# One loop of six iterations instead of a peeled and skewed one; the front's last steps reordered; column sums in pairs; idle matmuls in pauses

## The diff under test

Six things change.

1. TensorE's iteration is now `Fori(0, 6)` with all four squares and then all four multiplies, without `hint_back_edge`. No step is written out ahead of it or behind it. The other engines take both image groups in the same half step (`SEQUENCE` without the lag). The number of products is the same. The title that came with the change says that the loop's body lies in two blocks of the program.
2. The 18 column-sum matmuls are done in 9 pairs; the two of a pair write the upper and the lower 64 rows of the same bank. A pair waits for both batches.
3. The clears of banks move: one at the start instead of four, four (`C0` to `C3`) inside the front, none between the last sums and L634.
4. Three of the four `own_u` products, and their copies (now on ScalarE), come ahead of the last column sums. The Gram matrices of images 0 and 1 come earlier, and all four are copied before VectorE takes the maximum of the column sums.
5. Some bank assignments change to allow this.
6. Idle matmuls are added: 8 ahead of tile 3, 5, 4 and 3 in further pauses of the chain, 6 in the expert stage.

```diff
-FILL = {(0, 3): 11, (0, 9): 8}
+FILL = {(0, 3): 11, (1, 3): 5, (0, 9): 8, (1, 9): 4, (1, 12): 3}
+GELU_FILL = 6
...
-        PE_ORDER = ("E0 E1 E2 T0 E3 T1 Q0 T2 E4 T3 S0 Q1 E5 M0 M1 S1 T4 E6 S2 T5 M2 M3 Q2 E7 M4 M5 S3 T6 E8 S4 T7 M6 M7 "
-                    "Q3 E9 S5 T8 M8 M9 S6 T9 M10 M11 Q4 A0 M12 A1 M13 S7 A2 A3 V0 S8 V1 G0 G1 M14 M15 M16 M17 G2 G3").split()
+        PE_ORDER = ("E0 E1 E2 T0 W8 E3 T1 Q0 T2 E4 T3 S0 Q1 E5 S1 T4 E6 S2 T5 M0 Q2 M1 E7 S3 T6 E8 S4 T7 M2 "
+                    "Q3 M3 E9 S5 T8 S6 T9 M4 Q4 C0 C1 C2 A0 A1 M5 S7 A2 S8 G0 G1 C3 V0 A3 V1 M6 M7 G2 G3 U0 U1 U2 M8").split()
...
-        LAG = 1
-        SEQUENCE = []
-        for k in range(2 * ITERS + LAG):
-            SEQUENCE += [("I", t, k - t * LAG) for t in range(OT) if 0 <= k - t * LAG < 2 * ITERS]
+        SEQUENCE = [("I", t, k) for k in range(2 * ITERS) for t in range(OT)]
...
-            def sums(b):
-
-                pe.wait_ge(en_done, b + 1)
-                n = BATCH_UNITS[b]
-                mm(cs_bank[0:SUM_ROWS, 0:n * S], sel[b], ex[:, UNIT0[b]:UNIT0[b] + n, :].rearrange("p u n -> p (u n)"),
-                   start=(b == FIRST_SUM), stop=(b == LAST_SUM)).then_inc(cs_ps, 1)
+            def sums(pair):
+
+                pe.wait_ge(en_done, NG * (pair + 1))
+                for g, rows in enumerate(HALF_ROWS):
+                    b = NG * pair + g
+                    n = BATCH_UNITS[b]
+                    mm(cs_bank[rows, 0:n * S], sel[pair], ex[:, UNIT0[b]:UNIT0[b] + n, :].rearrange("p u n -> p (u n)"),
+                       start=(pair == 0), stop=(pair == PAIRS - 1)).then_inc(cs_ps, 1)
...
-            pe.wait_ge(at_sb, OWN)
-            clear(inv_bank[2])
-            pe.wait_ge(sub_done, len(BATCHES))
-            clear(inv_bank[3])
             pe.wait_ge(diag_done, 2)
             mm(spread_max[:, 0:2 * R], ones[0:R, :], diag[:, :, :].rearrange("p a n -> p (a n)"), start=True, stop=True)\
                 .then_inc(spread_ps, 1)
 
-            for i in range(2):
-                own_u(i)
+            own_u(OWN - 1)
...
+                    if j == 4:
+                        keep_busy(y_bank, GELU_FILL)
...
-            both(square, 0)
-            own_u(2)
-            both(multiply, 0)
-            both(square, 1)
-            own_u(3)
-            with nc.Fori(1, ITERS, 1, engines=[pe.engine], hint_back_edge=True):
-                both(square, 0)
-                both(multiply, 1)
-                both(multiply, 0)
-                both(square, 1)
-            both(multiply, 1)
+            with nc.Fori(0, ITERS, 1, engines=[pe.engine]):
+                for s in range(OWN):
+                    square(s)
+                for s in range(OWN):
+                    multiply(s)
```

More of the change, by code:

```diff
@@ L128 @@
 OWN_UNITS = OWN * NU
-SUM_ROWS = HU * len(BATCHES)
+PAIRS = len(BATCHES) // NG
+SUM_ROWS = 64 + HU * PAIRS
 SUM_COLS = max(BATCH_UNITS) * S
-FIRST_SUM, LAST_SUM = 0, len(BATCHES) - 1
 C_ID = 0
@@ L142 @@
 C_SEL = C_STACK + 64
-C_COLS = C_SEL + 2 * SUM_ROWS - HU
+C_COLS = C_SEL + 64 + HU * (PAIRS - 1)
 def build(nc, pat_own, pat_oth, w_tok, pos, b_tok, consts, wqk1, wv1, wproj1, bproj1, wqk2, bq2, bk2, wv2, bv2,
@@ L227, in build @@
         wcol = cst[0:R, C_W:C_W + 1]
-        sel = [cst[0:R, C_SEL + SUM_ROWS - (b + 1) * HU:C_SEL + 2 * SUM_ROWS - (b + 1) * HU] for b in range(len(BATCHES))]
+        sel = [cst[0:R, C_SEL + HU * (PAIRS - 1 - i):C_SEL + HU * (PAIRS - 1 - i) + 64] for i in range(PAIRS)]
         head = [cst[:, C_HEAD + h:C_HEAD + h + 1] for h in range(HU)]
@@ L273, in build @@
         emb_bank, qk_bank, tr_bank, sc_bank, cs_bank = bank[0:2], bank[2:4], bank[4], bank[5:7], bank[7]
[L274 to L280, removed]
+        at_bank = [tr_bank, emb_bank[1], tr_bank, tr_bank]
+        u_bank = [sc_bank[0], sc_bank[1], qk_bank[1], cs_bank]
+        inv_bank = [bank[0], bank[1], bank[4], qk_bank[0]]
+        spread_max = bank[4][:, 256:512]
         chain_bank = [bank[0:4], bank[4:8]]
@@ L373, in unit_view @@
             return b[0:R, 0:n * w].rearrange("p (a n) -> p a n", n=w)
-        PE_ORDER = ("E0 E1 E2 T0 E3 T1 Q0 T2 E4 T3 S0 Q1 E5 M0 M1 S1 T4 E6 S2 T5 M2 M3 Q2 E7 M4 M5 S3 T6 E8 S4 T7 M6 M7 "
-                    "Q3 E9 S5 T8 M8 M9 S6 T9 M10 M11 Q4 A0 M12 A1 M13 S7 A2 A3 V0 S8 V1 G0 G1 M14 M15 M16 M17 G2 G3").split()
+        PE_ORDER = ("E0 E1 E2 T0 W8 E3 T1 Q0 T2 E4 T3 S0 Q1 E5 S1 T4 E6 S2 T5 M0 Q2 M1 E7 S3 T6 E8 S4 T7 M2 "
+                    "Q3 M3 E9 S5 T8 S6 T9 M4 Q4 C0 C1 C2 A0 A1 M5 S7 A2 S8 G0 G1 C3 V0 A3 V1 M6 M7 G2 G3 U0 U1 U2 M8").split()
         DVE_ORDER = ("F0 F1 B0 F2 B1 F3 B2 B3 F4 S0 S1 B4 N0 N1 F5 S2 S3 B5 N2 N3 F6 S4 S5 B6 N4 N5 F7 S6 S7 B7 N6 N7 F8 S8 S9 "
-                     "B8 N8 N9 F9 S10 S11 B9 N10 N11 S12 S13 A0 N12 N13 S14 S15 N14 N15 S16 S17 N16 N17 G0 G1").split()
-        ACT_ORDER = ("T0 T1 Q0 T2 T3 X0 X1 Q1 T4 X2 X3 T5 X4 X5 Q2 T6 X6 X7 T7 X8 X9 Q3 T8 X10 X11 T9 X12 X13 Q4 A0 A1 X14 X15 "
-                     "A2 A3 V0 X16 X17 V1").split()
+                     "B8 N8 N9 F9 S10 S11 B9 N10 S12 S13 N11 A0 N12 N13 S14 S15 N14 S16 S17 G0 G1 N15 N16 N17").split()
+        ACT_ORDER = ("T0 T1 Q0 T2 T3 X0 X1 Q1 T4 X2 X3 T5 X4 X5 Q2 T6 X6 X7 T7 X8 X9 Q3 T8 X10 X11 T9 X12 X13 Q4 A0 X14 A1 "
+                     "X15 X16 A2 X17 V0 A3 V1 U0 U1 U2").split()
         POOL_ORDER = "R2 R3 R4 C0 N0 N1 R5 N2 N3 R6 N4 N5 R7 N6 N7 R8 N8 N9 R9 N10 N11 N12 N13 N14 N15 N16 N17".split()
-        LAG = 1
-        SEQUENCE = []
-        for k in range(2 * ITERS + LAG):
-            SEQUENCE += [("I", t, k - t * LAG) for t in range(OT) if 0 <= k - t * LAG < 2 * ITERS]
+        SEQUENCE = [("I", t, k) for k in range(2 * ITERS) for t in range(OT)]
         for k in range(11):
@@ L499, in _ @@
             pe.wait_ge(idle_ready, 1)
-            for b in (0, 1, 4, 5):
-                clear(bank[b])
+            clear(bank[0])
             def embed(i):
@@ L565, in scores, with clear_inverse @@
                     last.then_inc(sc_ps, 1)
-            def sums(b):
-                pe.wait_ge(en_done, b + 1)
-                n = BATCH_UNITS[b]
-                mm(cs_bank[0:SUM_ROWS, 0:n * S], sel[b], ex[:, UNIT0[b]:UNIT0[b] + n, :].rearrange("p u n -> p (u n)"),
-                   start=(b == FIRST_SUM), stop=(b == LAST_SUM)).then_inc(cs_ps, 1)
+            def sums(pair):
[5 more added lines that the diff above has]
+                       start=(pair == 0), stop=(pair == PAIRS - 1)).then_inc(cs_ps, 1)
+            def clear_inverse(s):
+                if s == 0:
+                    pe.wait_ge(h_done, TILES)
+                if s == 2:
+                    pe.wait_ge(xt_sb, TILES)
+                if s == 3:
+                    pe.wait_ge(qk_sb, QK_PIECES * len(CHUNKS))
+                clear(inv_bank[s])
             def own_at(s):
                 pe.wait_ge(an_done, 2)
[L577 to L582, removed]
+                if s >= 2:
+                    pe.wait_ge(at_sb, s if s == OWN - 1 else 1)
                 for t in range(NU):
-                    last = tr(at_bank[s % 2][0:S, t * R:(t + 1) * R], an[:, s, t, :], R)
+                    last = tr(at_bank[s][0:S, t * R:(t + 1) * R], an[:, s, t, :], R)
                 last.then_inc(at_ps, 1)
@@ L589, in own_v @@
                     pe.wait_ge(attn1_in, ATTN1_IN)
-                    pe.wait_ge(qk_sb, QK_PIECES * len(CHUNKS))
                 for i in range(PER):
@@ L601, in own_gram @@
                 pe.wait_ge(at_sb, s + 1)
-                if s == 0:
-                    clear(emb_bank[0])
-                if s == 1:
-                    pe.wait_ge(at_sb, OWN)
-                    clear(emb_bank[1])
                 if s >= 2:
@@ L613, in own_gram, with own_u @@
                 last.then_inc(gram_ps, 1)
[L615 to L619, removed]
+            def own_u(s):
+                if s < 2:
+                    pe.wait_ge(sub_done, len(BATCHES) - 1 + s)
+                if s % PER == 0:
+                    pe.wait_ge(v_sb, s // PER + 1)
                 for h in range(H):
                     p, rows = h // 2, slice(h % 2 * 64, h % 2 * 64 + S)
-                    last = mm(u_bank[i][rows, p * DH:(p + 1) * DH], at[:, s, h, :], vs[:, s, h * DH:(h + 1) * DH],
+                    last = mm(u_bank[s][rows, p * DH:(p + 1) * DH], at[:, s, h, :], vs[:, s, h * DH:(h + 1) * DH],
                               start=True, stop=True)
                 last.then_inc(u_ps, 1)
-            run(PE_ORDER, {"E": embed, "T": turn, "Q": qk, "S": scores, "M": sums, "A": own_at, "G": own_gram, "V": own_v})
-            pe.wait_ge(at_sb, OWN)
-            clear(inv_bank[2])
-            pe.wait_ge(sub_done, len(BATCHES))
-            clear(inv_bank[3])
+            run(PE_ORDER, {"W": lambda n: keep_busy(cs_bank, n), "E": embed, "T": turn, "Q": qk, "S": scores, "M": sums, "A": own_at, "G": own_gram, "V": own_v,
+                           "C": clear_inverse, "U": own_u})
             pe.wait_ge(diag_done, 2)
@@ L689, in chain @@
```

(53 more changed lines are left out.)

## The computation

```python
def vit(x):                                   # 32 images of 96x96x3
    h = patches(x) @ W + b                    # 36 patches, 768 -> 192
    h = concat([cls, h]) + pos                # 37 tokens
    # Nystrom attention: 12 heads of 16, 64 landmarks, tokens padded from 37 to 64
    q, k, v = split(layernorm(h) @ w_qkv.T)
    A = softmax(q @ k.T / 4)                  # attn1 = attn2 = attn3, since l = 1
    z = A.T / (max(col_sums of A) * max(row_sums of A))    # maxima over ALL images and heads
    for _ in range(6):
        xz = A @ z
        z = 0.25 * z @ (13 I - xz @ (15 I - xz @ (7 I - xz)))
    h = h + (A @ (z @ (A @ v))) @ w_proj.T + b_proj
    # then LN, self-attention, LN, a router over 8 experts (top 2), and all 8 experts with GELU
    return h
```

## Baseline

| | before |
|---|---|
| time, median of 3 runs | 200.29 us (199.01 to 201.76) |
| profiled execution, its own time | 200.34 us |
| span of its slowest core (core 7) | 198.5 us |
| spans of cores 0 to 7 | 193.6, 192.8, 191.1, 197.3, 194.8, 195.0, 194.7, 198.5 us |
| granted clock of cores 0 to 7 | 0.973, 0.971, 0.971, 0.956, 0.942, 0.964, 0.945, 0.940 |
| PE / DVE / ACT / POOL busy, core 7 | 178.6 / 96.1 / 73.8 / 48.6 us |

### One profiled run, no edit

How to read it: one execution, slowest core, us unless ns; L and a number is a source line. 1 busy time by engine, 2 the same in 40 slices (tenths; PEclk the granted TensorE clock), 3 DMA queues, 4 the chain that set the end, 5 groups by cost and what they waited for, 6 DMA issues and landing times. The chain is left out here.

```text
span 198.5 us, 6331 instructions; the slowest of 8 cores (191.1 to 198.5 us)
## 1 busy us (share of the span) xinstructions
PE 178.6 (90%) x2700; PEld 154.7 (78%) x2700; DVE 96.1 (48%) x339; ACT 73.8 (37%) x201; POOL 48.6 (24%) x97
## 2 busy tenths in 40 slices
PE   7786999999999999996699987999966899999992
PEld 6365997978797676785699977977855899999981
DVE  0043165783958829676347535581254343333321
ACT  2000447245374385020223431813447523333321
POOL 8052132242322303324346425200040000000000
PEclk9997599999999999999969999755899999999999
DMA  5999999991000000000000028943000000000000
GB/s 100 249 270 318 272 250 325 291 334 43 0 2 0 3 0 0 7 3 3 3 0 0 0 59 218 377 156 148 3 0 5 0 3 2 3 0 3 3 0 23
DMA packets 8029, 17.25 MB, mean 87 GB/s; under 512 B 1724, under 2 KB 4296, under 8 KB 8008
## 3 DMA queue, kind: packets, MB, share of 16 engines
q1 hardware_dynamic: 7892, 16.90, 28.8%
q10 hardware_dynamic: 116, 0.06, 0.1%
HBM read 16.84 MB, written 0.11 MB: 85 GB/s over the span
## 5 line engine op out<-in xcount | busy, mean ns | idle before, releaser
L975 ACT ACTIVATE ht_sb<-ps,b1t_sb 128x148 f32<-128x148 f32 x48 | 15.7, 381 | 20.2 <-PE ps L797 17.1
L1216 DVE TENSOR_TENSOR ht_sb<-ht_sb,cb_sb 128x148 f32<-128x148 f32 x48 | 13.4, 312 | 20.0 <-ACT ht_sb L975 19.7
L797 PE MATMUL ps<-xm_sb,w1t_sb 64*128 64x148 f32 x288 | 20.7, 292 | 1.6 <-ACT ht_sb L975 1.6
L797 PEld LDWEIGHTS ps<-xm_sb,w1t_sb 64*128 64x128 f32 x288 | 18.7, 187 | 3.2 <-ACT ht_sb L975 1.8
L813 PE MATMUL ps<-ht_sb,w2t_sb 128*64 128x148 f32 x288 | 19.9, 291 | 0.0
L515 PE MATMUL ps<-wtok_sb,pt_oth_sb 128*126 128x192 f32 x96 | 17.8, 336 | 2.2 <-DMA pt_oth_sb<-pat_oth 2.2
L1281 POOL TENSOR_TENSOR v_sb<-x_sb,cst_sb 128x228 f32<-128x228 f32 x24 | 14.5, 626 | 19.3 <-PE ps L648 19.1
L813 PEld LDWEIGHTS ps<-ht_sb,w2t_sb 128*64 128x64 f32 x288 | 17.9, 137 | 0.9 <-issue 0.9
L515 PEld LDWEIGHTS ps<-wtok_sb,pt_oth_sb 128*126 128x126 f32 x96 | 16.2, 194 | 2.7 <-DMA pt_oth_sb<-pat_oth 2.6
L1247 POOL TENSOR_TENSOR ex_sb<-ex_sb,rz_sb 114x304 f32<-114x304 f32 (+1 forms) x18 | 11.5, 639 | 26.1 <-DVE rz_sb L1039 26.1
L851 ACT ACTIVATE x_sb<-ps 128x228 f32<-128x228 f32 x24 | 8.7, 361 | 21.5 <-PE ps L648 20.5
(11 more groups left out here) (161 smaller groups left out, 286.1 us busy)
## 6 DMA issues: line engine op xcount, KB each, us to landing
w1t_sb<-w SPq DMA_DIRECT2D x8, 576.0 KB, 11.3
w2t_sb<-w SPq DMA_DIRECT2D x8, 576.0 KB, 5.4
pt_oth_sb<-pat_oth SPq DMA_DIRECT2D x8, 378.0 KB, 9.7
wqk_sb<-wqk SPq DMA_DIRECT2D x4, 192.0 KB, 8.3
wtok_sb<-w_tok SPq DMA_DIRECT2D x3, 192.0 KB, 3.7
pickt_sb<-pick SPq DMA_DIRECT2D x1, 512.0 KB
wv_sb<-wv SPq DMA_DIRECT2D x4, 72.0 KB
wproj_sb<-wproj SPq DMA_DIRECT2D x1, 288.0 KB
```

What stands on the lines that cost most here:

```text
L797: last = mm(h_bank[hidden_bank(j + i)][:, 0:MC], w1t[rows, e, f // 2, c, :], xm[rows, c, :], start=(c == 0), stop=(c == KC - 1))
L975: nc.scalar.activation(ht[:, j % RING, :], h_bank[hidden_bank(j)][:, 0:MC], ACT.Gelu, bias=b1t[:, e, f:f + 1])\
L1216: VE.tensor_tensor(ht[:, j % RING, :], ht[:, j % RING, :], cb[:, j // FC, :], ALU.mult).then_inc(hc_done, 1)
```

## On the chip

The kernel now needs 6.6% less time.

| | before | after |
|---|---|---|
| time, median | 201.02 us (199.01 to 202.73, 4 runs) | 187.11 us (186.97 to 187.52, 4 runs) |
| ratio, 95% interval | | 0.9342 [0.9261, 0.9424] |
| span, slowest core | 198.5 us (core 7) | 185.1 us (core 1) |
| spans of all cores | 191.1 to 198.5 us | 182.8 to 185.1 us |

The account below looks back on a forecast made before the run. TensorE was taken to bound the front, the iteration and the chain's half-speed part. The terms summed as 200.3 - 4 (front) - 3 (iteration) - 2.5 (chain) + 0.5 (idle matmuls) = 191.3 us; forecast 191 us, range 184 to 199.

Parts of the forecast that it names:

- Chain: Chain: five idle matmuls fill the 1.04 us pause ahead of 13 us at half clock; 2.5 us less counted.
- up to 5 us: Chain: most that comes back if the clock is kept, before VectorE and ScalarE bind; 2.5 us of it counted.
- cost about 0.5 us: Whole kernel: the added idle matmuls lengthen it by about 0.5 us.
- little: Front: the idle matmuls ahead of tile 3 cost little, since a wait for patches follows.
- Front: 4 us less: Front: net 4 us less from paired sums, clears and sums leaving the path, against three earlier own_u products.
- The pairs: Front: 18 column sums take about 9 us; paired in two array halves they should save about 4 us.
- the two clears: Front: the clears ahead of the maxima, 1.04 us, leave the path to the start of the iteration.
- Iteration: 3 us less: Iteration: 30.2 us before becomes 27 us with the single loop, counted as 3 us less.
- One slow first pass and five at 3.9: Iteration: the new loop runs one slow first pass and five at 3.9 us, 27 us in all.
- written-out code: Iteration: the excess over about 23 us for six passes is written-out code at the start, with TensorE in "issue".
- 12 and a rest: Iteration: a single loop writes out eight products instead of twelve, plus a rest.
- The way to slower: Iteration: without the hint each of five back edges waits for code, 1.4 us or more, clock falling; plus 15 us, 207 us.

## Afterwards

### Why the prediction was right, and which of its terms were off

The forecast was 191 us (184 to 199), faster with 0.74; measured were 187.1 us. The direction was right and the total within the range, 4 us too high. Each of the three stages was forecast to become shorter and did, but in the front and in the iteration the sizes came out near partly by luck, as terms that were left out or wrong offset each other.

The main cause of the outcome is TensorE's clock: with idle matmuls in its pauses it stays at 2.4 GHz in the chain, where the slowest core ran at 1.2 GHz for 13 us before. Taken out of the kernel after, the idle matmuls cost 5.8 us (192.9 against 187.1). Put alone into the kernel before, they bring it to 193.1 us (ratio 0.967 [0.9537, 0.9804]), half of the gain, but part of that is 0.8 us less of waiting for program code in the iteration, since they shift the code. The pairing of the column sums is worth nearly as much (192.3 us without it, 5.2 more), then comes the loop (191.2 us with the old one, 4.1 more). The three add up to 15.0 us, more than the 13.2 us from 200.29 to 187.11. The other changes of the front cost time: with unpaired sums the front is 85.9 us long, where it was 83.5 in the kernel before with idle matmuls. 1.4 us of that are `own_u` products: all four now stand ahead of the iteration and take 2.45 us, the last of them at half clock, where two took 1.05 us.

**Chain: the mechanism was right, the size was half.** The prediction named the 1.04 us pause and the 13 us at half clock and said "up to 5 us" but counted 2.5. The slowest core's chain went from 31.8 to 26.8 us, 5.0 less; the mean of the cores fell by 3.5. Without the new idle matmuls it was 30.7 us again on average, with the clock at 0.72 from 116 to 134 us on the slowest core. The Trainium skill ("TensorE: Matmul & The Clock Gate", section "What's actually happening") says that the gate's default is the throttled state and that activity releases it; by that rule, idle matmuls count as work for the gate, and the trace agrees: with them the granted clock of this stretch is 1.00, without them 0.72.

**Idle matmuls: "cost about 0.5 us" and the ones ahead of tile 3 "little".** In the kernel after the cost cannot be seen: its chains are as short (26.8 us) as the one of the kernel before that kept its clock without them. Put into the kernel before, where they shift the program's blocks, they brought a wait for code of 0.3 to 1.7 us into the chain of every core (28.0 us on average), and behind the longest one the clock fell (30.3 us). The gain of those ahead of tile 3 was missed: in the kernel before, five of the eight cores ran at half clock somewhere from 8 to 25 us, two of them with a front of 85.5 and 85.9 us and the slowest with 86.6, the others near 83.5. Alone in the kernel before, the idle matmuls shortened the mean front from 84.5 to 83.5 us and brought all cores to 83.0 to 84.0.

**Front: 4 us less, measured 5.0 on the slowest core and 2.9 on average.** The pairs were predicted to save about 4 us of about 9; the sums kept TensorE busy for 10.0 to 10.6 us unpaired and for 6.6 us paired, and with unpaired sums the front was 4.3 us longer. That the pairs overlap in the two column halves, read from the down projection, was right. Wrong was what the two clears would give back. The prediction took their 1.04 us off the path, but they only moved to an earlier place in the front, which has four clears as before and where TensorE has no slack. In their old place it now waits 0.91 us for VectorE's second maximum. The clock then falls, on all eight cores, where it had fallen on one; the pause is the likely cause, but no run fills it. The slowest core's 5.0 us hold about 3 us for a fall of its clock near 20 us that the idle matmuls took away (86.6 us, where cores without such a fall had 83.5), and the prediction had put that at "little".

**Iteration: 3 us less, measured 4.6 on the slowest core and 4.1 on average.** About 1 us of that are two `own_u` products that moved into the front; the prediction charged them there and did not credit them here. "One slow first pass and five at 3.9" came as said (5.97 us, then 3.90), but the first pass was put at 7.5. The reason given, written-out code, was right for the time lost before: TensorE waited for program three times on most cores, 3.2 us in all on average, and on four cores the clock fell behind the last wait. It was wrong for what is left: in the kernel after no matmul of the loop waits for code, and the first pass is slow since the clock goes to 0.50 behind the pause of 0.91 us, just ahead of the pass, and stays there for most of it. The prediction also miscounted: the kernel before writes out 16 products and not 12 and a rest (6 ahead of the loop, 8 in it, 2 behind), and it has 14 of them, with the two `own_u` products, to run as new code before its second pass; the kernel after has 8. Program comes in blocks, each of about 125 matmuls and their weight loads here, and the code's price depends on how many block borders the new code crosses. With all six passes written out the stage took 34.7 us instead of 25.4, with a wait of 1.0 to 1.6 us at nearly each new block of the core looked at. With four squares and a multiply written out ahead of the loop and three multiplies behind it, 13 products of new code, it took 24.5 us: they end just short of the border at which the 14 of the old loop wait 1.0 to 1.4 us.

**The way to slower, waits at each back edge, was not there.** Its price was also added up wrongly, 191 and 15 us being 206 and not 207. A body of about 410 instructions, put over three blocks and without a hint, took the same 187.1 us, and no matmul of it waited for program. What had been run once in the loop stayed at hand; only new code waited. The Trainium skill ("Runtime: NRT & Kernel Launch", section "Instruction fetch mechanics") states program blocks of 16 KB, 256 instructions, and 128 KB of such memory for TensorE; the 16 KB fetches and the three blocks kept agree. It also states that the fetch is hidden by the pace at which the sequencer issues; with these products of 38 columns it is not, by the waits of 1.0 to 1.6 us, and the measurement decides.

What the half-clock first pass would give back if the pause of 0.91 us ahead of it were filled too was not tried; for the pass itself the estimate is at most the 2.1 us between 5.97 and 3.90, and new code that is then run faster could wait more. The same holds for the pause of 0.62 us ahead of the experts: behind it the clock fell on the three slowest cores of the kernel after, which took 1.5 us longer there than the others.

### What to carry to other kernels

Look at the granted clock for every stage and every core: a pause of about a microsecond on the engine that bounds the stage cost up to 5 us behind it here, and idle matmuls in it cost nothing that could be measured. Look for the pauses that a change opens, too: here moving two clears and the last Gram products away left 0.91 us without work, and the clock fell behind it on every core. Idle matmuls also bring the cores closer together, and the slowest one counts. They move the code behind them, so read the waits for program again after adding them. Small matmuls written out are bounded by the arrival of program code (about 3.9 us for 256 instructions against about 2.5 us to run them); put them in a loop and enter as little new code as possible, for a loop's second pass was free of it here. Products of at most 64 weight columns are worth pairing in both column halves: the same 18 sums took 6.6 us instead of 10.0.

### What the runs showed of the hardware that was not expected

- With all passes written out, new program came in 16 KB fetches about 3.9 us apart (six intervals in 21 slices of 1.1 us). Between two waits stood 125 or 126 matmul records and as many weight loads. A pass of the loop has 192 and 192 and takes 3.76 us, so 256 instructions take 2.5 us. The weight loads of one core waited eight times for program, 11.0 us in sum.
- Half clock hides this. With the old loop in the kernel after, all cores met a block border 197 matmul records behind the first product: the two that had been at half clock until 87.4 and 88.2 us did not wait there, the one that was back at full clock at 84.8 us waited 1.13 us.
- A body laid over three program blocks cost nothing (187.07 us against 187.11 us).
- The same pause of 1.04 us was followed by a fall of the clock on most cores and by none on others (26.8 us for the chain on core 2 of the kernel before). Even a pause of 0.62 us was followed by one on three cores of eight in the kernel after. The outcome differs from core to core, so a kernel that leaves such pauses also has uneven cores: 7.4 us between the slowest and the fastest of the kernel before, 3.7 us with the idle matmuls alone put into it, and 2.3 us in the kernel after, against 4.8 us when they are taken out of it.
